# Experts chosen from logits ahead of the norm, one stream of 30 blocks, results of both batches scattered by token into ten buffers

**Trace summary.** How to read it: one execution, slowest core, us unless ns; L and a number is a source line. 1 busy time by engine, 2 the same in 40 slices (tenths; PEclk the granted TensorE clock), 3 DMA queues, 4 the chain that set the end, 5 groups by cost and what they waited for, 6 DMA issues and landing times.

```text
span 661.3 us, 8906 instructions
## 1 busy us (share of the span) xinstructions
PE 503.0 (76%) x2551; PEld 398.4 (60%) x2551; DVE 420.8 (64%) x1202; ACT 371.3 (56%) x736; POOL 323.9 (49%) x410
## 2 busy tenths in 40 slices
PE   3665889898989898784765896899968996886500
PEld 1644667686868687563644674688747885664300
DVE  3929789887887886677221388766654664564333
ACT  3255565848484845550311475598965984765404
POOL 0233743536353535553873061377000677777774
PEclk9677799989898987796756798999998997897855
DMA  7033506151415050400112555499736785664252
GB/s 241 24 121 99 202 15 210 28 192 46 155 33 185 18 201 9 145 1 16 46 47 87 177 160 161 145 290 304 237 128 223 245 252 164 183 203 138 72 171 80
DMA packets 31904, 90.16 MB, mean 136 GB/s; under 512 B 6752, under 2 KB 7232, under 8 KB 30480
## 3 DMA queue, kind: packets, MB, share of 16 engines
q1 hardware_dynamic: 26864, 79.23, 36.9%
q0 software_dynamic: 4992, 10.36, 4.7%
HBM read 65.82 MB, written 30.82 MB: 146 GB/s over the span
## 4 chain that ended last, share of the span: by engine, by line
PE 41%; POOL 21%; DVE 14%; issue 14%; ACT 7%; DMA 2%; SPq 0%; DVEq 0%; POOLq 0%; ACTq 0%
POOL y_back L1842 9%; PE ps L933 5%; PE ps L415 4%; PE ps L417 3%; PE ps L416 3%; DVE acc L1381 3%; PE ps L839 3%; ACT x L598 2%; POOL xs L1855 2%; PE ps L871 2%; PE ps L1058 2%; POOL rstdln L590 2%; PE ps L860 2%; PE ps L1055 2%; PE ps L857 2%
## 5 line engine op out<-in xcount | busy, mean ns | idle before, releaser
L1833 POOL DMA_INDIRECT x_sorted<-x,pos x64 | 62.9, 983 | 51.8 <-DVE le L70 24.6
L1842 POOL DMA_INDIRECT y_back<-z,did x44 | 43.9, 999 | 64.5 <-DVE z L1601 51.8
L1640 DVE TENSOR_TENSOR x_lo<-acc,x_hi 128x512 fp32r<-128x512 f32 x60 | 41.2, 686 | 41.9 <-ACT x_hi L1287 41.9
L598 ACT ACTIVATE x<-x,shiftln,rstdln 128x128 f32<-128x128 f32 x80 | 32.8, 483 | 56.6 <-POOL shiftln L592 56.6
L1381 DVE SCALAR_TENSOR_TENSOR acc<-raw,convw_sb,acc 128x512 f32<-128x512 f32 x72 | 57.5, 801 | 6.5 <-ACT raw L1151 5.2
L415 PE MATMUL ps<-wst,stage 128*128 128x512 f32 x120 | 52.2, 435 | 0.0
L417 PE MATMUL ps<-wst,stage 128*128 128x512 f32 x120 | 49.5, 412 | 0.0
L416 PE MATMUL ps<-wst,stage 128*128 128x512 f32 x120 | 49.3, 411 | 0.0
L933 PE MATMUL ps<-Wu_sb,h 128*128 128x128 f32 x256 | 42.8, 318 | 4.9 <-DVE h L1495 4.9
L933 PEld LDWEIGHTS ps<-Wu_sb,h 128*128 128x128 f32 x256 | 37.4, 222 | 9.6 <-DVE h L1495 6.4
L1287 ACT ACTIVATE x_hi<-ps,bsel 128x512 fp32r<-128x512 f32 x60 | 42.4, 707 | 0.0
(11 more groups left out here) (279 smaller groups left out, 1535.4 us busy)
## 6 DMA issues: line engine op xcount, KB each, us to landing
stage<-w_split SPq DMA_DIRECT2D x60, 512.0 KB, 4.9
w_split<-wst SPq DMA_DIRECT2D x8, 1024.0 KB, 10.2
xg<-x_sorted SPq DMA_DIRECT2D x30, 264.0 KB, 3.3
x_sorted<-in_pad SPq DMA_DIRECT2D x6, 1056.0 KB, 8.7
rows<-decay_rows SPq DMA_DIRECT2D x8, 512.0 KB, 4.9
y_back<-z SPq DMA_DIRECT2D x9, 256.0 KB, 3.2
wraw<-in_w1T SPq DMA_DIRECT2D x8, 256.0 KB, 9.0
wraw<-in_w2T SPq DMA_DIRECT2D x8, 256.0 KB, 9.5
```

Of the source, the lines that this page charges most:

```text
L598: ins = nc.scalar.activation(x[:, c, :], x[:, c, :], ACT.Identity, scale=stats[k][t % len(stats[k])][2][:, c:c + 1], bias=shift[k][t % len ...
L1640: V.tensor_tensor(h1_lo[i], h1[i], h1_hi[i].bitcast(F32), ALU.subtract).then_inc(s_hlo, 1)
L1833: L.indirect_dma_start(xs_d[b][:, :], bass.IndirectOffsetOnAxis(ap=pos[b][:, k, c:c + 1], axis=0), x3[b][:, c, :], None).then_inc(s_scat, 16)
L1842: L.indirect_dma_start(ys_d[b][:, :], bass.IndirectOffsetOnAxis(ap=did[n % RD][:, c:c + 1], axis=0), ysb[n % RY][:, c, :], None).then_inc( ...
```

**Old kernel.**

- median of 3 runs: 664.89 us (656.31 to 665.91)
- the profiled execution: its time, its span: 662.99 us, 661.3 us
- TensorE matmul busy: 503.0 us, 76% of the span
- VectorE, ScalarE, GpSimd busy: 420.8, 371.3, 323.9 us
- chain of waits, whole span: TensorE 41%, GpSimd 21%, VectorE 14%, issue 14%, ScalarE 7%
- indirect DMA issues on GpSimd: into x_sorted, into y_back: 64 with 983 ns mean, 60
- plain stores of results, batch 0: 15 of 256 KB

**Task.**

```python
E, C, F, K = 8, 128, 512, 2
# per batch: x2 (2048, 128) is what the first layer leaves
# x3 = layernorm(x2 + attention(x2)); the kernel computes it as layernorm(x2 @ KR)
logits = x3 @ router_w.T                     # (2048, 8)
top, idx = top_k(logits, 2)
gates = softmax over the two chosen (with a term of 1e-9 times the sum over all experts)
h = relu(x3 @ w1[e].T + b1[e])               # 512 hidden units
y = h @ w2[e].T + b2[e]                      # 128
out = layernorm(x3 + sum over the two chosen experts of gate * y)
```

**Change tried.** Each pair's experts are now chosen from the logits as they come from TensorE, before the norm's mean and deviation are known (the rows of the routing matrix have no mean left in them, and a positive factor doesn't change the order); the factor is applied to the differences of logits after the positions are known, for the gates. The logits get a product of their own (`logits`), ahead of the tokens' product (`half`), so that the sorting no longer follows the statistics. Batch 1's attention matrix and logits are computed ahead of the first block, its 8 token products in the first 8 of the steps q (four to a block), its norm is applied on GpSimd instead of VectorE, and its 32 scatters are issued in one piece behind the third block's results. Both batches' blocks form one loop of 30, with blocks loaded across the seam. Batch 0's results too are scattered by token from GpSimd, with their destinations worked out by VectorE as for batch 1, and read by plain DMAs; the plain stores and the indirect gathers of batch 0 are gone. Ten buffers hold results instead of six, and batch 0's four tiles are finished at blocks 21, 23, 25 and 27.

```diff
-QS = QA + 13
+PREP = tuple(range(QA, QA + NCHUNK // 4))
+QS = QA
...
-        RH, RU, RY, RD, LAG = 4, 3, 6, 8, 2
-
-        ORDER = (0, 1, 2, 4, 5, 6, 7, 3)
+        RH, RU, RY, RD, LAG = 4, 3, 10, 12, 2
+
+        ORDER = tuple(range(NT))
         TURN = {u: r for r, u in enumerate(ORDER)}
-        SUM_AT = {NBK + 7: 0, NBK + 10: 1, NBK + 12: 2}
+        SUM_AT = {NBK + 6: 0, NBK + 8: 1, NBK + 10: 2, NBK + 12: 3}
...
             def back(u):
 
                 b, i = divmod(u, NT // NB)
-                for n in range(NB * NBK - RY, NB * NBK):
+                for n in range((b + 1) * NBK - RY, (b + 1) * NBK):
                     sp_.wait_ge(*kept(n))
-                if u >= 5:
-                    sp_.wait_ge(s_ln["ln4"][0].sem, s_ln["ln4"][0].per * TURN[u - 5] + 2)
+                if u >= 4:
+                    sp_.wait_ge(s_ln["ln4"][0].sem, s_ln["ln4"][0].per * TURN[u - 4] + 2)
+                else:
+                    sp_.wait_ge(s_yg, 2 * NT)
                 sp_.dma_start(yl[u], ys_d[b][0:2 * T, :].rearrange("(s p c) q -> p s c q", s=2, p=P)
-                              [:, :, CH * i:CH * (i + 1), :]).then_inc(s_yl[u - 4], 16)
+                              [:, :, CH * i:CH * (i + 1), :]).then_inc(s_yl[u % 4], 16)
...
+            load_x(0)
+            load_x(1)
+            last = NB * NBK
+            for n in range(last):
+                e = load_up(n)
+                if n + 2 < last and (n + 2) // NBK == n // NBK:
+                    load_x(n + 2)
+                load_down(n, e)
+                if n + 2 < last and (n + 2) // NBK != n // NBK:
+                    load_x(n + 2)
+                if n + 1 in SUM_AT:
+                    back(SUM_AT[n + 1])
+                if n - 4 in SUM_AT:
+                    store(SUM_AT[n - 4])
+            store(NT // NB - 1)
...
+            dve.wait_ge(s_lg, b + 1)
+            st.inc(V.tensor_copy(lg[:], psl[:, 0:TC * NE].rearrange("p (c e) -> p c e", c=TC)))
+            yield
+            st.then(dve, V.tensor_reduce, m1[:], lg[:], AX.X, ALU.max)
...
+            scale = rstd3[:, TC * b:TC * (b + 1)]
+            dve.wait_ge(s_ln3r, 4 * TC // 4 * (b + 1))
+            st.then(dve, V.tensor_tensor, dd[:], dd[:], scale, ALU.mult)
+            yield
+            st.then(dve, V.tensor_tensor, gz[:], gz[:], scale.unsqueeze(2).to_broadcast([P, TC, NE]), ALU.mult)
...
+            def logits(b, bank):
+
+                pe.wait_ge(s_KI, b + 1)
+                for c in range(TC):
+                    u = NT // NB * b + c // CH
+                    mm = pe.matmul(bank[:, c * NE:(c + 1) * NE],
+                                   x2T[:, u, (c % CH) * P:(c % CH + 1) * P], KR[b][:, P:P + NE], start=True, stop=True)
+                mm.then_inc(s_lg, 1)
...
+            def experts():
+                last = NB * NBK * FT
+                attention(1, ps[7], 0)
+                turn_x(0)
+                attention(1, ps[7], 1)
+                turn_x(1)
+                logits(1, ps[7])
+                up(0)
+                up(1)
+                for q in range(last):
                     n, f = divmod(q, FT)
                     if q + LAG < last:
                         up(q + LAG)
-                    if f == 1 and n + 2 < NBK * (b + 1):
+                    if f == 1 and n + 2 < NB * NBK:
                         turn_x(n + 2)
-                    if q == QA:
-                        attention(1, ps[7], 0)
-                    if q == QA + 1:
-                        attention(1, ps[7], 1)
-                    if QA + 2 <= q < QA + 2 + TC // 2:
-                        half(TC // 2 + q - QA - 2, ps[7], 1)
+                    if q in PREP:
+                        half(TC // 2 + PREP.index(q), ps[7], 1)
                     down(q)
-                    if f == 2 and n > NBK * b:
+                    if f == 2 and n > 0:
                         turn_y(n - 1)
                     if q == QS + 3:
-                        ranks(1, ps[7])
-                turn_y(NBK * (b + 1) - 1)
+                        ranks(1, ps[5])
+                turn_y(NB * NBK - 1)
...
-                if b == 1:
-                    if n >= NBK + 1:
-                        dve.wait_ge(s_did, n - NBK)
-                    V.tensor_scalar(didf[:], mine, kind, float(T), ALU.not_equal, ALU.mult).then_inc(s_did0, 1)
+                if n >= 1:
+                    dve.wait_ge(s_did, n)
+                V.tensor_scalar(didf[:], mine, kind, float(T), ALU.not_equal, ALU.mult).then_inc(s_did0, 1)
                 dve.wait_ge(s_gdif, 2 * (n + 1))
                 V.tensor_tensor(gsel[n % RD][:], gsel[n % RD][:], gdif[:], ALU.add).then_inc(s_gsel, 1)
-                if b == 1:
-                    if n >= NBK + RD:
-                        dve.wait_ge(*kept(n - RD))
-                    dve.wait_ge(s_did0, n + 1 - NBK)
-                    V.tensor_tensor(did[n % RD][:], didf[:], xg[n % 2][:, :, P + 1], ALU.add).then_inc(s_did, 1)
+                if n >= RD:
+                    dve.wait_ge(*kept(n - RD))
+                dve.wait_ge(s_did0, n + 1)
+                V.tensor_tensor(did[n % RD][:], didf[:], xg[n % 2][:, :, P + 1], ALU.add).then_inc(s_did, 1)
...
+            def experts():
+                sort = sorter_dve(dve, 1, ps[7], ps[5])
                 done = None
-                for n in (NBK * b, NBK * b + 1):
+                for n in range(2):
+                    weave((attention, attention2)[n](1, ps[7]))
                     low_x(n)
                     weave(dest(n))
-                for q in range(NBK * FT * b, NBK * FT * (b + 1)):
+                for q in range(NB * NBK * FT):
                     n, f = divmod(q, FT)
                     i = q % RH
                     dve.wait_ge(s_hhi, q + 1)
                     V.tensor_tensor(h1_lo[i], h1[i], h1_hi[i].bitcast(F32), ALU.subtract
                                     ).then_inc(s_hlo, 1)
-                    if f == 2 and n + 2 < NBK * (b + 1):
+                    if f == 2 and n + 2 < NB * NBK:
                         low_x(n + 2)
                         weave(dest(n + 2))
-                    if f == 3 and n > NBK * b:
+                    if f == 3 and n > 0:
                         take_y(n - 1)
-                    if q == QA:
-                        weave(attention(1, ps[7]))
-                    if q == QA + 1:
-                        weave(attention2(1, ps[7]))
-                    if QA + 3 <= q < QA + 3 + TC // 2:
-                        weave(stats3(TC // 2 + q - QA - 3))
-                    if QA + 5 <= q < QA + 5 + TC // 2:
-                        weave(logits3(TC // 2 + q - QA - 5))
-                        weave(norm3(TC // 2 + q - QA - 5))
-                    advance(sort, {0: 7, 1: 6, 2: 4, 3: 6, 5: 7, 6: 7, 7: 5, 8: 5}.get(q - QS, 0))
+                    if q - 1 in PREP:
+                        weave(stats3(TC // 2 + PREP.index(q - 1)))
+                    advance(sort, {0: 6, 1: 6, 2: 5, 4: 11, 5: 3, 6: 2, 10: 2, 11: 5, 12: 4, 13: 4}.get(q - QS, 0))
                     if n in SUM_AT:
                         if f == 0:
                             done = finish(SUM_AT[n])
                         advance(done, (0, 2, 4, 4)[f])
-                take_y(NBK * (b + 1) - 1)
-
-            sort0 = sorter_dve(dve, 0, ps[0])
+                take_y(NB * NBK - 1)
...
-                for _ in range({(NT, 6): 13, (NT, 7): 10, (NT + 1, 0): 14, (NT + 1, 1): 9, (NT + 1, 2): 2}.get((i, g), 0)):
+                        yield from stats3(2 * (g - 2) + k)
+                for _ in range({(NT, 2): 9, (NT, 3): 8, (NT, 4): 2, (NT, 5): 14, (NT, 6): 2, (NT, 7): 5, (NT + 1, 0): 8}.get((i, g), 0)):
...
+                if b == 1:
+                    pool.wait_ge(s_ln3r, 4 * (v + 1))
+                    for c in range(4 * v, 4 * v + 4):
+                        ins = L.tensor_scalar(x3[b][:, c - TC, 0:P], xp[:, c // 2 % 4, c % 2, :], rstd3[:, c:c + 1],
+                                              shift3[:, c:c + 1], ALU.mult, ALU.add)
+                        if c % 2:
+                            ins.then_inc(s_ln3n, 1)
...
             def experts():
-                for n in range(NB * NBK):
-                    for g in range(TC // 2):
-                        if (QA + 4 + g) // FT == n:
-                            norm3(TC // 2 + g)
-                    if n >= NBK + 1:
+                for n in range(4):
+                    for v in range(TC // 4):
+                        if (PREP[2 * v + 1] + 2) // FT == n:
+                            norm3(TC // 4 + v)
+                    if n >= 1:
                         put_y(n - 1)
-                    if 3 <= n - NBK < 11:
-                        get_y(3 * (n - NBK - 3), 3 * (n - NBK - 2))
-                    if 5 <= n < 13:
-                        scatter(1, 4 * (n - 5), 4 * (n - 4))
+                scatter(1, 0, 2 * TC)
+                for n in range(4, NB * NBK):
+                    put_y(n - 1)
                     if n in SUM_AT:
```

(129 more changed lines are left out.)

51 lines of the change are left out of this document (11 added, 40 removed).

**After the run.** Slower: a run takes 0.64% more time than it did.

The changed kernel takes 667.82 us (median of 20 runs, 662.86 to 670.43) against 662.75 us before (20 runs): a ratio of 1.0064, interval 1.0043 to 1.0085. It is 0.6% slower; the forecast was 616 us, with a range of 599 to 639. The ratio is taken over the fast runs alone and not from the two medians, so it isn't quite their quotient.

A forecast was written before the change was run, and what follows sets the result against it. GpSimd was taken to set the end: positions near 398 us, 32 scatters to 439, 27 results to 577, four norms to 589, gaps to 593, a 21 us tail to 614; time near 616 us, range 599 to 639.

The forecast's parts named there:

- GpSimd sets the end: In batch 1 GpSimd's queue of scatters and norms, not TensorE, decides the end; its work runs to 593 us.
- 32 scatters and 27 blocks of results: On GpSimd behind the positions: 32 scatters at 1.28 us take 41 us, 27 results at 5.1 us take 138 us.
- Start of batch 1's scatter: On GpSimd, batch 1's 32 scatters begin when its positions are ready, near 398 us.
- Finishes of batch 0: On GpSimd, four norms of about 3 us bring 577 to 589 us, a few gaps to 593 us.
- Tail: After GpSimd's last scatter: 31 us before, less 10 us for eight gathers that go, leaves 21 us.
- TensorE doesn't bind: TensorE alone, at 6.46 us a block from near 428 us, would load its last weights near 564 us.
- The rival named beforehand: Batch 0's scatters crowd the DMA queues: 1.8 us an issue, not 1.28; 140 issues add 73 us, 689 us; slower given 0.02.

**Why the prediction was wrong.**

The main cause, as measured: batch 0's results and the finishing of batch 0's four tiles went into GpSimd's in-order queue, and from block 21 on the kernel went at the pace of that queue and of the waits tied to it, not at TensorE's. Up to block 20 the change had made up for a start 15 us late (block 20's weights at 521.1 us, before 520.7). GpSimd's long run of issues had by then begun 36 us later than forecast, at 433.8. After that its blocks lost 12 us while SyncE held back weights until batch 0's last scatter had landed, and more in the finishes. With the four tiles finished behind the last block, and nothing else altered, the kernel took 649.35 us, 0.9765 of before, where the changed one stands at 1.0064. With half of batch 0's scatters left out as well it took 639.38 us.

The forecast summed GpSimd's work to a last scatter at 593 us and added a tail of 21, which made a span of 614 us. Its parts, against what was measured:

- **GpSimd sets the end: right.** With the finishes moved behind the last block it issued from 434.7 to 615.0 us without idling; with half of batch 0's scatters left out too, it waited for TensorE's results and ended at 606.6. Fifteen more issues put the last scatter 18.7 us later, their full price. 32 scatters and 27 blocks of results were priced at 41 + 138 = 179 us and took 180.2 with the finishes moved. In the changed kernel itself the end is GpSimd's work and the waits of the finishes together.
- **Start of batch 1's scatter, put at 398 us when the positions are ready: 433.8, the largest miss (36 us).** Two things set it. In program order the scatter stands behind the results of blocks 0 to 2, which could not exist by 398: in the kernel before, block 2's results were stored at 409.4. And the blocks began later, so that block 2's scatters started at 428.6, 19 us after that. The separate logits products, which the forecast put at nothing, took 5.0 us in the last rounds of the first layer and 6.8 us ahead of the first block. Computing them twice pushed the last scatter back by 14 us and the time by about 11. A third thing was overlooked without costing anything: the scattered rows hold the gates too, and the gates now come behind the positions (420.9 against 405.8), though still ahead of block 2's results.

```profile
409.39 0.33 SPq L514 DMA_DIRECT2D y_back<-z  x1
```

- **Finishes of batch 0, priced as four norms of 3 us and a few gaps (16 us in all): 25.5 us.** The norms themselves took 8.9 us with the gaps beside them; 10.6 us were waits for results and 6.0 longer issues. Work was counted where a ring of waits had to be: results, scatters, norm, ScalarE, next results, 17.3 us for two blocks in place of 12.9. It turned as slowly with half of batch 0's scatters left out, when GpSimd had no backlog. Putting the norm ahead of the scatters brought the time to 0.9953 of before, 7 us less than the changed kernel.
- **Tail, put at 31 - 10 = 21 us because the last gathers go: 27.0 us** (639.5 to 666.5). In the kernel before the loads of batch 1's results were issued from 632.5 us on, and VectorE was adding the first of them at 636.7, while GpSimd's gathers went on until 641.5. The gathers were never in series with that work, so taking them away could not shorten it by all of their 10 us.

```profile
632.52 0.39 SPq L523 DMA_DIRECT2D h<-y_back  x1
636.72 0.69 DVE L1623 TENSOR_TENSOR x<-h,x 128x512 f32<-128x512 f32 x1 [13.48 <-DMA h<-y_back]
640.50 1.02 POOL L1855 DMA_INDIRECT xT_sb<-y_back,pos  x1 [0.30 <-issue]
```

- **TensorE doesn't bind, with its last weights put at 564: 580.2 with the finishes moved.** The pace of 6.46 us a block held, but block 8 began at 444.4 in place of the 428 assumed. With half of batch 0's scatters left out as well, the last weights came at 579.4 and the last scatter ended at 606.6, later than the 593 of the forecast. So GpSimd's sum was not the only one that was too short.

398 + 36 for the start, 180 for the issues, 25.5 for the finishes and 27 for the tail make 666.5 us, the span measured.

The Trainium skill (TensorE: Matmul & The Clock Gate, the table at its head) says that GpSimd works its queue strictly first in, first out. By that a scatter whose data are ready waits for every item ahead of it; the trace agrees: the rows of batch 1's scatter were complete at 421.1, yet GpSimd issued the rest of block 1's results, idled 3.14 us for block 2's and issued those before the scatter began at 433.8.

The rival named beforehand, issues slowed to 1.8 us by crowded DMA queues, did not come about: an issue took 1.29 us all in (180.2 us for 140), as before.

What stays open: what the ring's last 3 us a round consist of with the norm moved ahead; what fills the end of the span behind ScalarE's last operation (7.4 us in the changed kernel, 2.5 with fifteen more issues); and what SyncE's stop costs by itself, since no run moved the read-backs alone and GpSimd issued through the stop without idling.

**What to carry to other kernels.**

Price an engine that issues indirect DMAs by program order, not by the sum of its work: write down for each item what it waits for and what waits behind it, down to every column of the rows that are sent. A short operation that another engine needs (here a norm's scale, about 2 us) belongs ahead of a bulk issue or behind the loop: moving the norm ahead was worth 7 us, moving the whole finish behind the loop 18. A read-back in the queue that also loads weights stopped them for 13 us here; what that costs alone was not measured. And a product split off to get a result earlier loads its stationary operand again, 11.8 us here for two of them.

**What was not expected of the hardware.**

A product with eight moving columns cost nearly as much as one with 136. The split-off logits take 64 passes with 128x8 outputs (L985), in which the weight loads are nearly as long as the products:

```profile
L985 PEld LDWEIGHTS ps<-KR,xT_sb x64: 187/333/338, 264.7 to 380.5; 128*128 128x128 f32 x64
L985 PE MATMUL ps<-KR,xT_sb x64: 222/361/362, 264.7 to 380.6; 128*128 128x8 f32 x64
```

The columns after the count are shortest, median and longest in ns, then first and last start. These durations overlap, so the price is better read from how far the passes are apart. At a granted clock of 0.50, the lower of TensorE's two levels (1.2 GHz), 32 of them took 6.83 us, 213 ns each. In the kernel before the same eight columns rode along with the 128 of the tokens' product, under one load of the same operand, and at the same clock 8 such passes took 2.18 us, 272 ns each. First the changed kernel, then the one before:

```profile
374.09 6.83 PE L985 MATMUL ps<-KR,xT_sb 128*128 128x8 f32 x32
```

```profile
273.48 2.18 PE L988 MATMUL ps<-KR,xT_sb 128*128 128x136 f32 x8 [4.07 <-ACT xp L1237]
```

So a pass with a seventeenth of the columns was only a fifth shorter. That the load is what is left is the likely reason; no run tests it. The Trainium skill (TensorE: Matmul & The Clock Gate, LDWEIGHTS) gives a weight load's time by the operand's columns alone, P / 1.2 ns for P columns, from which 107 ns is the estimate for 128 of them. The trace agrees that few moving columns don't make a pass short, but the passes here are twice that estimate apart.
